# Retention in wider score windows with the decay moved into queries and keys

## The edit

The half state goes, with its sums, its mask and its products. Each chunk of keys is scored with all later queries of the tile (128, 96, 64 and 32 of them). The decay is put in the queries (gamma to the n) and the keys (gamma to the minus m) as VectorE takes them out of PSUM, which also replaces two copies on ScalarE. The scores then need only a causal mask on their four diagonal blocks of 32 by 32: VectorE masks those, ScalarE copies the other six blocks, two banks each at a time; the fourth tile is masked whole on VectorE. All four tiles use the same columns of the banks R. The values are spread from a transpose in blocks on VectorE. The order of the work changes on TensorE, ScalarE and VectorE.

```diff
-HALVES = 2
-HALF = P // HALVES
 PAIR = 2
-DEPTH = [HALF - c % (CHUNKS // HALVES) * CHUNK for c in range(CHUNKS)]
-S_AT = [sum(DEPTH[:c]) for c in range(CHUNKS)]
-S_TILE = sum(DEPTH)
-S_HALF = S_TILE // HALVES
+S_DIAG = CHUNKS * CHUNK
+S_TILE = CHUNKS * (CHUNKS + 1) // 2 * CHUNK
+S_FIRST, S_STEP = (3, 2, 0, 1), (2, 2, 8, 1)
+SHARED = TILES - 1
+MASKS, COPIES = 2 * SHARED + 1, 2 * SHARED
...
+        def window(ap, c):
+
+            blocks = ap.rearrange("p (b n) -> p b n", n=CHUNK)
+            last = S_FIRST[c] + S_STEP[c] * (CHUNKS - 1 - c)
+            return blocks[:, S_FIRST[c]:last + 1:S_STEP[c], :]
...
                 def scores(t):
-                    pair, n = t // PAIR, t % PAIR
                     if t == 0:
                         pe.wait_ge(kx_act, r.count(1, 1))
                         pe.wait_ge(kx_dve, r.count(1, 1))
-                        pe.wait_ge(half_ok, r.count(1, 1))
+                        pe.wait_ge(qd_ok, r.count(1, 1))
+                        pe.wait_ge(kt_ok, r.count(1, 1))
+                        pe.wait_ge(vt_ok, r.count(1, 1))
                         pe.wait_ge(tanh_ok, r.count(1, 1))
-                    elif t == PAIR:
-                        pe.wait_ge(masked, r.count(TILES, PAIR))
+                    else:
+                        pe.wait_ge(masked, r.count(MASKS, 2 * t))
+                        pe.wait_ge(copied, r.count(COPIES, 2 * t))
                     for c in range(CHUNKS):
-                        at, w = n * S_TILE + S_AT[c], DEPTH[c]
                         for g in range(QUAD):
-                            mm = nc.tensor.matmul(
-                                R[g][:, at:at + w], kx[quad(g), t * CHUNKS + c, :, :],
-                                q_in[quad(g), t, c * CHUNK:c * CHUNK + w],
-                                start=True, stop=True, skip_group_check=True)
-                    if n == PAIR - 1:
-                        mm.then_inc(scored, 1)
-
-                def retention(t):
+                            queries = qd[quad(g), t, c * CHUNK:].rearrange("p (b n) -> p b n", n=CHUNK)
+                            mm = nc.tensor.matmul(window(R[g][:, 0:S_TILE], c), kx[quad(g), t * CHUNKS + c, :, :],
+                                                  queries, start=True, stop=True, skip_group_check=True)
+                    mm.then_inc(scored, 1)
+
+                def earlier_tiles(t):
+
                     if t == 0:
                         if r.past():
                             pe.wait_ge(res1, r.count(2, 0))
-
                         if r.past(PHASES):
                             pe.wait_ge(state_ok, r.count(1, 1 - PHASES))
-                        pe.wait_ge(vx_ok, r.count(1, 1))
-                        pe.wait_ge(half_ok, r.count(1, 1))
-                        pe.wait_ge(qd_ok, r.count(1, 1))
-                    pe.wait_ge(masked, r.count(TILES, t + 1))
                     if t == TILES - 1 and has_f:
                         pe.wait_ge(res2, f.count(2, 1))
-
                     dst = F[0] if t == TILES - 1 else RET
-
+                    opens = t in (0, TILES - 1)
                     for g in range(QUAD):
                         nc.tensor.matmul(dst[quad(g), t * P:(t + 1) * P], state[quad(g), ly, st, t, :],
-                                         qd[quad(g), t, :], start=True, stop=False, skip_group_check=True)
-                    for g in range(QUAD):
-                        nc.tensor.matmul(dst[quad(g), t * P + HALF:(t + 1) * P], half_state[quad(g), t, :],
-                                         qd[quad(g), t, HALF:P], start=False, stop=False, skip_group_check=True)
+                                         qd[quad(g), t, :], start=opens, stop=False, skip_group_check=True)
+
+                def retention(t):
+                    if t == 0:
+                        pe.wait_ge(vx_ok, r.count(1, 1))
+                    if t < SHARED:
+                        pe.wait_ge(masked, r.count(MASKS, 2 * t + 2))
+                        pe.wait_ge(copied, r.count(COPIES, 2 * t + 2))
+                    else:
+                        pe.wait_ge(masked, r.count(MASKS, MASKS))
+                    dst = F[0] if t == TILES - 1 else RET
                     for c in range(CHUNKS):
-                        w = DEPTH[c]
                         for g in range(QUAD):
-                            at = S_AT[c]
                             mm = nc.tensor.matmul(
-                                dst[g * CHUNK:(g + 1) * CHUNK, t * P + c * CHUNK:t * P + c * CHUNK + w],
-                                vx[:, t, c, g, :], S[t][:, g, at:at + w],
+                                dst[quad(g), t * P + c * CHUNK:(t + 1) * P].rearrange("p (b n) -> p b n", n=CHUNK),
+                                vx[:, t, c, g, :], window(S[t][:, g, :], c),
                                 start=False, stop=(c == CHUNKS - 1), skip_group_check=True)
                     mm.then_inc(ret_done, 1)
...
+                if has_r:
+                    project(r, 3)
                 if has_r and has_f:
                     whole_sums()
                 if has_r:
                     by_token()
                 if tail is not None:
                     last_product()
-                if has_r:
-                    project(r, 3)
                 if has_f:
                     z2_transposes()
-                if has_r:
-                    half_sums()
...
                     scores(2)
+                    earlier_tiles(0)
+                    earlier_tiles(1)
+                    earlier_tiles(2)
+                    retention(0)
                     scores(3)
-                    retention(0)
                     retention(1)
                     retention(2)
                 if has_r and not has_f:
                     pe.wait_ge(prep, PREP_ALL)
                     pe.wait_ge(prep_pool, PREP_POOL)
                 if has_r:
-                    retention(3)
+                    earlier_tiles(3)
                     if not r.final:
                         z1_transposes(r.after(1))
+                    retention(3)
                     output_projection()
...
+                def copy_scores(t, h):
+
+                    banks = slice(PAIR, QUAD) if h == 0 else slice(0, PAIR)
+                    if h == 0:
+                        act.wait_ge(scored, r.count(TILES, t + 1))
                         if r.past():
+                            act.wait_ge(ret_done, r.count(TILES, t + 1 - TILES))
+                    else:
+                        act.wait_ge(masked, r.count(MASKS, 2 * t + 1))
+                    nc.scalar.activation(S[t][:, banks, S_DIAG:], RB[:, banks, S_DIAG:S_TILE],
+                                         ACT.Copy).then_inc(copied, 1)
+
+                def spread_values():
+
+                    act.wait_ge(vb_ok, r.count(1, 1))
+                    if r.past():
+                        act.wait_ge(ret_done, r.count(TILES, 0))
                     for j in range(QUAD):
+                        dst = vx[quad(j), :, :, :, j * DH:(j + 1) * DH].rearrange("p t c g e -> p (t c) g e")
+                        src = vb[quad(j), :].rearrange("p (b g e) -> p b g e", g=QUAD, e=DH)
+                        ins = nc.scalar.copy(dst, src)
+                    ins.then_inc(vx_ok, 1)
...
                     projection(r, 2)
                 if tail is not None:
                     last_transposed()
                 if has_r:
+                    for j in range(KX_DVE, QUAD):
+                        keys(j)
+                    projection(r, 3)
                     values()
-                    projection(r, 3)
                 if has_f:
                     z2_high()
                 if has_r:
+                    keys_by_token()
                     tanh()
-                    for j in range(KX_DVE, QUAD):
-                        keys(j)
                 if has_f:
                     gelu(0)
                     gelu(1)
                 if has_r:
-                    input_normalise(r)
+                    copy_scores(0, 0)
+                    copy_scores(0, 1)
                 if has_f:
                     gelu(2)
                     gelu(3)
                 if has_r and not has_f:
                     act.wait_ge(prep, PREP_ALL)
                 if has_r:
-                    for c in range(CHUNKS):
-                        spread_values(c)
+                    copy_scores(1, 0)
+                    copy_scores(1, 1)
+                    spread_values()
+                    input_normalise(r)
+                    copy_scores(2, 0)
+                    copy_scores(2, 1)
                     if not r.final:
                         first_normalise(r.after(1))
                         z1_high(r.after(1))
-                        projection(r.after(1), 0)
...
+                def decayed(dst, n, at):
+                    b = r.layer * OUTS + n
+                    dve.wait_ge(projected, r.count(OUTS, n + 1))
+                    return nc.vector.scalar_tensor_tensor(
```

(137 more changed lines are left out.)

22 lines of the change are left out of this document (6 added, 16 removed).

## The program it belongs to

```python
D = where(n >= m, gamma[h] ** (n - m), 0)     # gamma[h] = 1 - 2 ** (-5 - h)
for i in range(2):
    p = layer_norm(x, ln1_g[i], ln1_b[i]) @ proj_w[i] + proj_b[i]
    q, k, v, xo = split(p, 4)                  # q, k, v by head: (B, 16, L, 8)
    scores = einsum('bhld,bhmd->bhlm', q, k) * D
    ret = einsum('bhlm,bhmd->bhld', scores, v)
    ret = (ret * silu(xo)) @ reto_w[i] + reto_b[i]
    x = x + ret
    h = layer_norm(x, ln2_g[i], ln2_b[i])
    x = x + gelu(h @ ffn1_w[i] + ffn1_b[i]) @ ffn2_w[i] + ffn2_b[i]
x = layer_norm(x, lnf_g, lnf_b)
```

## Baseline

| | before |
|---|---|
| time, median of 3 runs | 791.59 us (791.39 to 792.61) |
| the profiled execution | 793.46 us, span 791.7 us |
| TensorE matmul busy | 739.6 us (93%) |
| TensorE weight loads busy | 622.4 us (79%) |
| VectorE busy | 592.8 us (75%) |
| ScalarE busy | 496.4 us (63%) |
| GpSimd busy | 331.9 us (42%) |
| chain that ended last | PE 78%, ACT 10%, DVE 5%, issue 5% |
| mean granted clock of TensorE | 0.979 |

### Profiler output for the unedited kernel

One profiled execution on the slowest core, in us unless ns is written; L12 is line 12 of the kernel. 1 busy time (PEld: TensorE's weight loads), 2 busy tenths in 40 slices (PEclk: granted clock), 3 DMA queues, 4 the chain that ended last, 5 costly groups with the idle time before them and its releaser, 6 DMA issues.

```text
span 791.7 us, 34924 instructions
## 1 busy us (share of the span) xinstructions
PE 739.6 (93%) x15040; PEld 622.4 (79%) x15040; DVE 592.8 (75%) x2068; ACT 496.4 (63%) x1138; POOL 331.9 (42%) x390
## 2 busy tenths in 40 slices
PE   5999999999999999999999999999999999999973
PEld 3878878888878888888887888888888778888862
DVE  5566677787867868787776878777787887769656
ACT  3477666667766667766566676665677666676710
POOL 6422235263353426335452533534353443535441
PEclk9599999999999999999999999999999999999995
DMA  4000000000000101001000011000000010100000
GB/s 165 3 29 2 4 3 3 3 22 11 29 2 3 30 3 30 2 3 29 3 30 3 2 29 30 3 4 29 3 29 3 3 30 2 29 4 15 2 16 26
DMA packets 19481, 13.35 MB, mean 17 GB/s; under 512 B 768, under 2 KB 18560, under 8 KB 19328
## 3 DMA queue, kind: packets, MB, share of 16 engines
q1 hardware_dynamic: 17600, 9.54, 4.0%
q10 hardware_dynamic: 1728, 1.59, 0.6%
HBM read 6.93 MB, written 4.19 MB: 14 GB/s over the span
## 4 chain that ended last, share of the span: by engine, by line
PE 78%; ACT 10%; DVE 5%; issue 5%; DMA 1%; POOL 0%; DVEq 0%; ACTq 0%; POOLq 0%
PE F L462 15%; PE R L417 14%; PE RET L450 6%; ACT z_h L540 5%; PE F L297 5%; PE R L301 5%; PE RET L441 4%; PE R L305 4%; PE F L305 4%; PE F L298 3%; PE F L301 3%; DVE z_l L737 3%; PE R L297 3%; PE R L298 3%; ACT hid L623 3%
## 5 line engine op out<-in xcount | busy, mean ns | idle before, releaser
L1047 POOL TENSOR_TENSOR rs<-vv,power 128x4 f32<-128x4 f32 (+1 forms) x144 | 125.4, 892 | 380.6 <-DVE vv L708 336.1
L869 DVE TENSOR_TENSOR S<-R,con 128x768 f32<-128x768 f32 x128 | 116.6, 952 | 70.2 <-PE R L417 69.8
L608 ACT COPY vx<-vt 32x128 f32<-32x128 f32 x512 | 150.7, 294 | 7.2 <-DVE hbias L749 1.6
L417 PEld LDWEIGHTS R<-q_in,kx 32*128 32x128 f32 x4096 | 126.9, 190 | 31.1 <-issue 25.2
L417 PE MATMUL R<-q_in,kx 32*128 32x64 f32 (+1 forms) x4096 | 136.7, 276 | 4.1 <-DVE S L869 1.9
L462 PE MATMUL F<-w,hid 128*128 128x128 f32 x1024 | 122.8, 278 | 2.5 <-ACT hid L623 1.7
L462 PEld LDWEIGHTS F<-w,hid 128*128 128x128 f32 x1024 | 116.7, 192 | 5.0 <-ACT hid L623 3.9
L623 ACT ACTIVATE hid<-F,f1bias 128x512 f32<-128x512 f32 x128 | 82.5, 683 | 28.5 <-PE F L301 28.4
L1043 POOL TENSOR_TENSOR X<-X,row 128x512 f32<-128x512 f32 x64 | 81.7, 1277 | 23.0 <-DVE Z L702 23.0
L540 ACT ACTIVATE z_h<-F 128x512 fp32r<-128x512 f32 x64 | 37.9, 593 | 77.8 <-PE F L305 77.8
L297 PE MATMUL F<-z_h,w_h 128*128 128x512 f32 x128 | 57.3, 448 | 13.6 <-ACT z_h L540 12.7
(11 more groups left out here) (112 smaller groups left out, 1399.6 us busy)
## 6 DMA issues: line engine op xcount, KB each, us to landing
xin<-x_dram SPq DMA_DIRECT2D x16, 256.0 KB, 4.0
out_dram<-OUT SPq DMA_DIRECT2D x16, 256.0 KB, 2.8
w<-ffn_w_dram ACTq DMA_DIRECT2D x2, 512.0 KB, 7.2
wp<-proj_w_dram ACTq DMA_DIRECT2D x1, 512.0 KB, 4.9
row<-rows_dram SPq DMA_DIRECT2D x1, 512.0 KB, 9.1
con<-consts_dram SPq DMA_DIRECT2D x1, 418.0 KB, 5.1
wo_in<-reto_w_dram SPq DMA_DIRECT2D x1, 128.0 KB, 5.9
ws_in<-sign_w_dram SPq DMA_DIRECT2D x1, 64.0 KB, 6.9
```

Of the source, the lines that this page charges most:

```text
L417: mm = nc.tensor.matmul(R[g][:, at:at + w], kx[quad(g), t * CHUNKS + c, :, :], q_in[quad(g), t, c * CHUNK:c * CHUNK + w], start=True, stop ...
L608: ins = nc.scalar.copy(vx[j * CHUNK:(j + 1) * CHUNK, :, c, :, j * DH:(j + 1) * DH], v[:, :, :, j, :])
L869: nc.vector.tensor_tensor(S[t][:, :, :].rearrange("p g (h n) -> p g h n", h=HALVES), RB[:, :, at:at + S_TILE].rearrange("p g (h n) -> p g ...
L1047: nc.gpsimd.tensor_tensor(dst, src, power[:, 0:dst.shape[1]], ALU.pow).then_inc(done, 1)
```

## On the chip

The edit saved 0.6% of the run time.

The changed kernel takes 788.64 us (median of 15 runs, 786.51 to 790.26) beside 792.06 us for the kernel before (15 runs, 790.78 to 796.41). The ratio is 0.994, with a 95% interval of 0.9925 to 0.9954: faster, by 0.6%, or 4.8 us by the ratio (3.4 us by the medians), about 0.15 us in each of the 32 turns. The forecast was 779 us, 13 us faster.

The account below looks back on a forecast made before the run. TensorE, busy 93% of the span, was taken to bound the kernel. Per turn 0.9 + 0.4 - 0.5 - 0.4 gave a gain of 0.4 us, 12 us in all: 779 us, between 763 and 803.

Parts of the forecast that it names:

- this step: TensorE, next turn's transposes ahead of the last retention: z_h and z_l ready earlier, a gain put at 0.4 us per turn.
- the net of the products removed and widened: TensorE's work per turn: half state's products and half sums removed, wider query windows added, net about 0.9 us less.
- The half state's products: TensorE, products with the half state removed: 28.5 us busy for three tiles of four, counted as 0.9 us less per turn.
- The half sums: TensorE, sums feeding the half state's products removed: 14.6 us busy, counted as 0.4 us less per turn.
- Wider windows in the retention: TensorE's retention products: 320 query columns a group in place of 192, put at 0.1 us more per tile.
- Wider windows in the scores: TensorE's scores: 32 instructions at 31 ns each, seemingly a floor of issue or weight loads, so nothing counted.
- the rival that would have made the kernel slower: Scores' 128-column products not hidden, 0.2 us more per tile, both waits in full: 0.5 us longer turns, 808 us; slower 0.32.
- The decayed keys ahead of the second normalise: VectorE, between second norm and normalise: a 0.71 us operation delays the feed-forward's start, 0.4 us lost after gains ahead of it.
- The wait of the last scores for masks: TensorE, tiles sharing one place in the banks: last scores wait for third tile's masks and copies, about 0.5 us idle.

## Afterwards

### Why the prediction was right in direction and wrong in size

The forecast was a gain of 0.4 us in each turn, 779 us; the kernel went from 792.06 to 788.64 us, a ratio of 0.994, which is 0.15 us a turn. Below, a price is the change of the ratio to the kernel before times 792 us, over 32 turns.

**The main cause.** The kernel is faster because TensorE transposes the next turn's normalised input ahead of the last tile's retention and not behind it. With that one move taken back the changed kernel took 806.14 us, ratio 1.0145, so the move is worth 16 us (0.51 us a turn) and without it the change would have made the kernel 1.45% slower. The rows show the mechanism: z_h on ScalarE and z_l on VectorE no longer stand in a row behind the transposes. VectorE, which had waited 34.1 us in all for z_h (34.3 us with the move taken back), waits 3.9 us. The adding of the retention comes 2.58 us after the start of the fourth tile's work, where it comes 3.12 us after it with the move taken back; this 0.54 us is the whole price. The prediction had this step and put it at 0.4 us. The move was tested in the changed kernel alone, not in the kernel before.

**The step that failed: the net of the products removed and widened, counted at 0.9 us a turn.** The prediction took 0.9 us for the half state's products and 0.4 us for the half sums, less 0.4 us for wider windows. The runs give 0.65 and 0.13 less 0.53, which is 0.25 us. The next three paragraphs take them one by one.

**The half state's products, counted at 0.9 us a turn: too high.** The kernel before without them took 772.15 us, 20.8 us less or 0.65 us a turn, and 3.3 us of that are stops of another kind (below), as far as one execution of each shows. The prediction went from the group's busy time (28.5 us for three of four tiles, 1.2 us a turn) and took some off for overlap; its 0.9 us is what the group's spacing in the timeline gives, four times 0.22 us. Neither is its price: a tile shrank from 0.95 to 0.84 us, by 0.11 and not by 0.22, because without the group the masked products start 0.35 us after the state's products, where the group itself had started after 0.24 us.

**The half sums, counted at 0.4 us: too high.** Taking them out as well, with VectorE's mask of them, gave 768.74 us, 4.1 us more or 0.13 us a turn, while TensorE's wait for z_h at the feed-forward's start rose from 12.5 to 26.4 us. They had stood in front of a wait. In the changed kernel their place is such a wait again.

**Wider windows in the retention, counted at 0.1 us a tile: a little too low.** The changed kernel with the old widths took 772.05 us, 16.9 us less, 0.13 us a tile and 0.53 us a turn. So the windows gave back most of what the half state's products had cost: 16.9 of 20.8 us.

**Wider windows in the scores, counted at nothing: right.** A tile's 32 matmuls take 1.02 us at 64 and 32 columns and at 128 to 32 columns alike (32 ns each, where the prediction read 31). So the rival that would have made the kernel slower, scores that are not hidden, did not come. Its 0.2 us a tile against a gain of 0.4 us would also have been 0.4 us a turn, or 805 us, rather than 808.

**The decayed keys ahead of the second normalise, counted at 0.4 us after gains: the place was right, the reason in part.** From the adding of the retention to the normalise it is 3.42 us for 2.83. Two operations now stand there, the decayed keys and the first spreading of the keys, and only one fits in the wait for GpSimd's roots. With the spreading moved behind the normalise it is 2.89 us again, so the decayed keys' own 0.75 us delays the normalise by 0.06 us only, and the kernel took 780.44 us, 7.8 us less (0.24 us a turn). That nearly reaches the time that was forecast.

**The wait of the last scores for masks, counted at 0.5 us: wrong place, too high.** The state's products of three tiles and a retention stand between the third tile's scores and the fourth's and cover it: 1.48 us from 399.28 to 400.76, without a gap in the rows. The wait that did come is at the second tile: in every other turn 0.21 us, and 3.0 us in the first 33 us of the kernel. All waits for masks together went from 1.9 to 5.8 us, 0.12 us a turn.

**Sum.** Priced by runs, -0.65 and -0.13 for the half state, +0.53 for the windows and -0.51 for the transposes make -0.76 us a turn; the kernel gained 0.15 us. The other 0.61 us are losses: the waits for masks read 0.12 us, and 0.49 us are left for the decayed keys and all that moved with them, for which the prediction had 0.4. So the forecast missed 0.25 us in this way: 0.65 us too much for the net of the products, 0.38 us too much for the mask wait, 0.11 too little for the transposes and 0.09 too little for the losses. That the two large errors have opposite signs is luck. The timelines give the same balance without any experiment, as means of 31 turns in us:

```
from, to                                            before  changed  transposes back  spreading moved
fourth tile's state products, adding                  3.55     3.03             3.63             3.03
adding, normalise                                     2.83     3.42             3.42             2.89
normalise, first product of the feed-forward          2.71     2.51             2.52             2.89
that product, next turn's fourth tile                14.08    14.06            14.07            13.98
```

The transposes take 0.52 us from the first stretch of the kernel before, and the two operations on VectorE put 0.59 us on the second, of which the third gives back 0.20 us. In the fourth stretch, where three tiles' products stand, removed and widened products cancel. Moving the spreading wins back 0.53 us in the second stretch and loses 0.38 us of it in the third, where in every other turn TensorE waits for the state sum on VectorE (0.92 us in its rows). What of the 0.49 us is left beside the 0.24 us of the spreading was not isolated, and the prices need not add up exactly, since each was taken with the other parts in one state.

**Stops for instructions: real, but not the cause.** TensorE's stops at places 256 instructions apart sum to 8.3 us before and 1.3 us after, in one profiled execution of each. But four nearly empty products a tile, which bring the retention's instructions back to the old number, cost 6.6 us in all and brought the gaps only to 3.6 us. That the stops explain the gain was my first theory after the result, and it fell: it says 7 us, more than the whole gain, and cannot tell why one move of four transposes, with not one instruction more or less, turns the sign. Whether some of the gain is fewer stops is open.

### What to carry to other kernels

Price a group that is to be removed not by its busy time or its spacing but by where the next group would start without it; a group in front of a wait is worth little (here 0.13 of 0.4 us). When an operation is added to the engine that makes the next stage's input, look for a wait that it can fill, and for the second such operation look again, because the wait is used up. A short transpose whose result passes through two other engines is worth trying ahead of the last long piece of TensorE's work; here it was worth 0.51 us a turn.

### What the runs showed of the hardware

TensorE can stop at places 256 instructions apart, with nothing to wait for. In the kernel before, gaps of up to 0.93 us show at 19 of 119 such places (one of them is a wait). All 14 gaps inside its runs of masked products lie there, 6.8 us, and there a load and a matmul are issued every 15 ns (32 of each in 0.49 us). The Trainium skill, page "Runtime: NRT & Kernel Launch", section "Instruction fetch mechanics", says that instructions come in blocks of 16 KiB or 256 instructions and that crossing a block is mostly hidden. The packets of 16384 bytes and the places of the gaps agree with the first. Most crossings are hidden here too (100 of 119 show no gap); 18 gaps, of 7.9 us together, were not.

More columns cost nothing in the scores (32-row products, 1.02 us a tile either way) and 0.13 us a tile in the retention (128-row products of 32 weight columns). The Trainium skill, page "TensorE: Matmul & The Clock Gate", section "The mechanism" under "Part 3: Packing small matmuls — row/col tiling", says that a weight load overlaps a matmul under way only when its row group differs. That fits the retention, where all products use all rows; no run here separates it from other reasons.

The first turn ran at half the TensorE clock (granted clock 0.50, the level of 1.2 GHz, from 30 to 37 us in the kernel before, with TensorE busy all the time, where in the changed kernel it was 1.00 from 34 us on), and the last turns were hit the other way round (0.80 from 750 to 760 us after, 1.00 before). To the first output projection the changed kernel was 2.2 us faster (36.93 us for 39.09), from the last one to the end 2.6 us slower (37.2 us for 34.7). The two nearly cancel in these two executions. One execution of each kernel was traced, so no run shows whether they belong to the change.
